# A one-core Trainium2 layer kernel: GpSimd adds two biases at other moments, the second in 512-column parts

## The chip, the cores and the metric

The kernel runs on one core of one Trainium2 chip (trn2). The metric is the device time of one execution in microseconds (us). Three executions of the kernel before took 604.24, 604.63 and 603.14 us; their median is 604.24 us.

A core has five engines that run their own instruction streams and meet through semaphores: TensorE (PE in the profile, its weight loads PEld), VectorE (DVE), ScalarE (ACT), GpSimd (POOL) and SyncE (SP). Here SP starts nearly all transfers. SBUF is the on-chip memory that all of them use, PSUM the memory that TensorE writes its results to.

## The reference

The input is `x`, two sequences of 128 tokens with 2048 features. Three residual steps follow, each on the layer norm of what stands in `x`:

```python
x = x + xattn(layernorm(x), ctx)         # both operands rounded to 8-bit levels, then one matmul
x = x + attn(layernorm(x), ...)          # 32 heads of 64: softmax(q k^T / 8) v, then @ attn_ow + attn_ob
x = x + ffn(layernorm(x), ...)           # below
# ffn: probs = softmax(y @ W_router.T), the best 2 of 8 experts, weights scaled to sum 1 -> combine
#      h = y @ A.T (16 numbers for each expert), hw = h * combine
#      out = y @ W_base.T + b_base + (hw @ B) * 2
```

Two vectors of 2048 numbers matter here: the **output bias** `attn_ob`, which belongs to the second step's result and so must be in `x` before the third layer norm is taken of it, and the **base bias** `b_base`, which belongs to the third step and so must not be in `x` before the third layer norm has read it.

## The kernel before, in words

The token state `x` stays in SBUF as `x[128 tokens, b, 2048]`, with b the sequence (0 or 1). A weight matrix comes from memory in pieces of 1 MB: piece j (0 to 3) of chunk w holds a quarter of the contraction for 512 output columns. SP loads a piece into `raw[:, j]`. ACT rounds it into `w_hi` (line 387, `split` of the scalar block), DVE writes the remainder `raw - w_hi` into `w_lo` (line 685, `split` of the vector block), and PE multiplies three times, hi by hi, hi by lo and lo by hi, so that the product keeps float32 accuracy (line 950, `tokens_piece`, with tokens as rows; line 969, `features_product`, with features as rows). Chunks are numbered in the order in which they are used: w 0 to 11 are v, q, k and then q, k, v of the further groups of heads; w 12 to 15 (`OW0` + n) are the output projection; w 16 (`BASE0`) is base chunk 0; w 17 (`LORA`) holds the expert matrices A with the router; w 18 to 20 (`LORA` + 1 to 3) are base chunks 1 to 3. `split(w, j)` below names the two instructions by chunk and piece. A ready piece raises `w_ready`, a used one `w_used`.

Each engine works through a list written out by hand, in order: whatever stands behind a waiting instruction on an engine waits too.

- **Layer norm.** DVE takes statistics of x by 512 columns, then `normalise(b)` (line 551) writes `xn` and raises `normalised`. The count is 1 and 2 after the second layer norm (sequences 0 and 1), and 3 and 4 after the third. PE turns `xn` by 16 transposes (line 913, `turn_xn`) into PSUM, ACT copies the result to `xT_hi` in four instructions (line 335, `xT_round`), and DVE subtracts to `xT_lo` in four (line 627, `xT_rest`, reading PSUM and `xT_hi`) and raises `xT_ready`.
- **Around the third layer norm.** PE does the last output chunk (w 15) first for sequence 0, then for sequence 1, with the transposes of sequence 0 between pieces 2 and 3 of sequence 1. Meanwhile DVE has, in this order: `normalise(0)`, `split(16, 0)`, `split(16, 1)`, the four `xT_rest` of sequence 0, then the update of x for the last columns of sequence 1 (line 780), statistics, `split(16, 2)`, `normalise(1)`, `split(16, 3)`, and `xT_rest` of sequence 1. PE begins base chunk 0 for sequence 0 only when `xT_ready` has reached 12, that is, after the fourth `xT_rest` of sequence 0.
- **The router.** PE does chunk 17 (line 1139), DVE takes the top 2 of 8 and multiplies `h` by the weights (line 861), which raises `hw_ready` once for each sequence. Behind it DVE has `split(19, 0)`, then two small instructions that bring the transposed `hw` from PSUM (lines 866 and 868), then `split(19, 1)` and `split(19, 2)`, then `out_update(0)`.
- **The end.** `out_update(c)` (line 876) adds the finished sum of 512 columns in PSUM to x, for both sequences, and raises `out_ready`. There are two pairs of PSUM banks for four chunks, so PE waits for `out_ready` 2 (`out_update(0)` done) before it starts base chunk 2 (w 19), and for `out_ready` 4 before base chunk 3. SP stores each part of x once it is updated.
- **POOL.** After some constants at the start, POOL loads the v bias and the output bias into `rows` by its own queue (lines 270 and 271), adds the output bias to both sequences of x, each once `normalised` has counted that sequence's second layer norm (line 275), loads the expert matrix B over the output bias (line 278), waits until the last v has been stored, loads the base bias (line 280), and adds it to x, each sequence once its third layer norm has been taken (line 284). All four additions are of 128 x 2048 float32 numbers in place. DVE waits for the output bias before the first update of the output projection, and for `bias_added` 4 before `out_update(0)`.

Of the kernel before, what the change touches and what calls it, by code (L numbers as in the profile page):

```python
# [17 lines left out]
B, T, D = 2, 128, 2048  # L18
# [7 lines left out]
CH = D // COLS  # L26
PIECES = 4
# [18 lines left out]
def perceiver_layer(nc, x_in, ctx_pieces, quant_in, qkv_pieces, qk_bias_in, v_bias_in, ow_pieces, ob_in,  # L46
# [3 lines left out]
    ALU = mybir.AluOpType  # L50
# [3 lines left out]
    with ctx:  # L54
        def sb(name, shape, dt=fp32):
            return ctx.enter_context(nc.sbuf_tensor(name, shape, dt))

        def sem(name):
            return ctx.enter_context(nc.semaphore(name))


        x = sb("x", [P, B, D])
# [27 lines left out]
        rows = sb("rows", [P, 2, D])  # L90
# [61 lines left out]
        normalised = sem("normalised")  # L152
# [5 lines left out]
        w_used = sem("w_used")  # L158
# [15 lines left out]
        bias_added = sem("bias_added")  # L174
# [6 lines left out]
        hw_ready = sem("hw_ready")  # L181
# [18 lines left out]
        def columns(n):  # L200

            return bass.ds(n * COLS, COLS)
# [52 lines left out]
        @block.gpsimd  # L255
        def _(pool):
            pool.memset(rows[:, :, :].rearrange("p a n -> p (a n)").bitcast(fp16), BASE16).then_inc(ctx_clear, 1)
            pool.memset(ident_h[:, :], 0.0).then_inc(ident_zero, 1)
            pool.memset(ident[:, :], 0.0).then_inc(ident_zero, 1)
            pool.memset(ones_h[:, :], 1.0).then_inc(constants, 1)  # L260
            for e in range(EXPERTS):
                ins = pool.memset(expert_ids[:, e:e + 1], float(e))
            ins.then_inc(constants, 1)
            pool.wait_ge(ident_zero, 2)
            for m in (ident_h, ident):
                pool.affine_select(out=m[:, :], in_=m[:, :], compare_op=ALU.not_equal, fill=1.0, base=0,
                                   pattern=[[-1, P]], channel_multiplier=1).then_inc(constants, 1)

            pool.wait_ge(ctx_used, CTX_PIECES)
            pool.dma_start(rows[:, 0, :], v_bias_in.partition_broadcast(P)).then_inc(row_in[0], 16)  # L270
            pool.dma_start(rows[:, 1, :], ob_in.partition_broadcast(P)).then_inc(row_in[1], 16)
            pool.wait_ge(row_in[1], 16)
            for b in range(B):
                pool.wait_ge(normalised, b + 1)
                pool.tensor_tensor(x[:, b, :], x[:, b, :], rows[:, 1, :], ALU.add).then_inc(bias_added, 1)

            pool.wait_ge(bias_added, B)
            pool.dma_start(expert_b, expert_b_in).then_inc(row_in[1], 16)
            pool.wait_ge(v_stored, B * GROUPS)
            pool.dma_start(rows[:, 0, :], base_bias_in.partition_broadcast(P)).then_inc(row_in[0], 16)  # L280
            pool.wait_ge(row_in[0], 32)
            for b in range(B):
                pool.wait_ge(normalised, B + b + 1)
                pool.tensor_tensor(x[:, b, :], x[:, b, :], rows[:, 0, :], ALU.add).then_inc(bias_added, 1)


        @block.scalar
# [239 lines left out]
        def _(dve):  # L527
# [343 lines left out]

            def out_update(c, bank):
                for b in range(B):
                    dve.wait_ge(out_summed, B * c + b + 1)
                    xc = x[:, b, c * COLS:(c + 1) * COLS]
                    dve.tensor_tensor(xc, xc, ps[:, bank + b, :], ALU.add).then_inc(out_ready, 1)

            dve.wait_ge(bias_added, 2 * B)
            out_update(0, SET_B)
            split(LORA + 2, 3)  # L880
            out_update(1, SET_A)
            for j in range(PIECES):
                split(LORA + 3, j)
            out_update(2, SET_B)
            out_update(3, SET_A)

# [337 lines left out]
```

## Time and profile before

| | us |
|---|---|
| median of three executions | 604.24 (603.14 to 604.63) |
| the profiled execution, its time | 606.48 |
| its span in the trace | 604.7 |
| PE busy in the span | 561.2 |
| DVE busy | 323.9 |
| ACT busy | 270.7 |
| POOL busy | 32.4 |

The mean granted clock of TensorE in that execution was 0.988 of full. The time of an execution stands 1.78 us above the span of the same execution (606.48 - 604.7), and the profiled one stands 2.24 us above the median of the three.

How to read it: the "chain that ended last" is followed back from the last instruction, at each step to what released it or to the instruction before it on its engine; what is on the chain sets the time. "Issue" in it is time in which the engine waited for nothing that the profile shows. A line of a timeline gives start, duration, engine, line of the kernel, operation, tiles written and read, shape, how many instructions were merged, and in brackets the idle time before them with what ended it. The duration of a DVE or POOL instruction includes time in which it stood in the engine and could not proceed.

### The profile page before, as it was taken

How to read it: one execution, taken by the hardware profiler on the slowest of the kernel's cores; microseconds unless marked ns; L12 is line 12 of the kernel's file. 1: busy time of each engine (PE TensorE's matmuls, PEld its weight loads, DVE VectorE, ACT ScalarE, POOL GpSimd, SP SyncE). 2: the span in 40 equal slices, each digit the busy share in tenths (PEclk: the TensorE clock that was granted, in tenths of full speed). 3: DMA queues.
4: the chain of work that ended last, by engine and by line, in shares of the span. 5: the costliest groups of instructions: out<-in, count | busy, mean ns of one | idle time of the engine just before them, and what ended most of it. 6: DMA issues, size and time to landing. Idle time of an engine off the chain costs nothing.

```text
span 604.7 us, 8560 instructions
## 1 busy us (share of the span) xinstructions
PE 561.2 (93%) x3450; PEld 472.1 (78%) x3450; DVE 323.9 (54%) x412; ACT 270.7 (45%) x335; POOL 32.4 (5%) x26
## 2 busy tenths in 40 slices
PE   0698875999999999999999999999999979999997
PEld 0343423899999998999989999888888868988886
DVE  4475567373456434564346633476095596397330
ACT  2686555253365434654346544345253352452310
POOL 5000000700000000000000000000000034000000
PEclk9999997999999999999999999999999989999999
DMA  8999999685454345534545345464166311776310
GB/s 327 422 420 422 421 422 416 245 310 185 166 180 166 140 163 186 208 139 141 188 169 196 139 156 192 174 242 148 62 247 242 137 38 37 279 277 234 115 36 35
DMA packets 19033, 127.32 MB, mean 211 GB/s; under 512 B 2368, under 2 KB 2368, under 8 KB 3904
## 3 DMA queue, kind: packets, MB, share of 16 engines
q1 hardware_dynamic: 18432, 122.78, 53.7%
q0 software_dynamic: 576, 4.19, 1.8%
q8 instruction: 18, 0.29, 0.2%
q14 instruction: 7, 0.06, 0.0%
HBM read 124.86 MB, written 2.10 MB: 210 GB/s over the span
## 4 chain that ended last, share of the span: by engine, by line
PE 84%; DMA 11%; DVE 2%; issue 1%; ACT 1%; SPq 0%; DVEq 0%; ACTq 0%
PE ps L950 44%; PE ps L969 31%; DMA ctx_raw<-ctx_pieces 8%; DMA raw<-qkv_pieces 3%; PE ps L899 2%; PE ps L1028 1%; PE ps L1051 1%; PE ps L1139 1%; PE ps L1038 1%; PE ps L1153 1%; DVE rows L597 1%; PE ps L913 1%; DVE w_lo L685 0%; SPq L211 0%; ACT soft L309 0%
## 5 line engine op out<-in xcount | busy, mean ns | idle before, releaser
L685 DVE TENSOR_TENSOR w_lo<-raw,w_hi 128x2048 fp32r<-128x2048 f32 x80 | 186.7, 2344 | 175.6 <-ACT w_hi L387 175.6
L387 ACT ACTIVATE w_hi<-raw 128x2048 fp32r<-128x2048 f32 (+1 forms) x84 | 155.8, 1859 | 193.3 <-PE ps L950 115.9
L969 PE MATMUL ps<-xT_hi,w_hi 128*128 128x256 f32 x512 | 146.5, 286 | 0.0
L969 PE MATMUL ps<-xT_lo,w_hi 128*128 128x256 f32 x512 | 144.8, 283 | 0.0
L969 PE MATMUL ps<-xT_hi,w_lo 128*128 128x256 f32 x512 | 144.8, 283 | 0.0
L950 PE MATMUL ps<-w_hi,xT_hi 128*128 128x512 f32 x256 | 102.5, 400 | 9.5 <-DVE w_lo L685 6.1
L950 PE MATMUL ps<-w_lo,xT_hi 128*128 128x512 f32 x256 | 101.6, 397 | 0.0
L950 PE MATMUL ps<-w_hi,xT_lo 128*128 128x512 f32 x256 | 101.6, 397 | 0.0
L969 PEld LDWEIGHTS ps<-xT_hi,w_hi 128*128 128x128 f32 x512 | 98.1, 192 | 1.3 <-issue 0.5
L969 PEld LDWEIGHTS ps<-xT_lo,w_hi 128*128 128x128 f32 x512 | 98.2, 192 | 0.0
L969 PEld LDWEIGHTS ps<-xT_hi,w_lo 128*128 128x128 f32 x512 | 98.2, 192 | 0.0
L950 PEld LDWEIGHTS ps<-w_hi,xT_hi 128*128 128x128 f32 x256 | 49.4, 193 | 20.5 <-issue 10.4
L899 PE MATMUL ps<-rows,soft 128*128 128x512 f16 x128 | 49.9, 390 | 10.5 <-ACT rows L320 8.8
L950 PEld LDWEIGHTS ps<-w_hi,xT_lo 128*128 128x128 f32 x256 | 49.2, 192 | 10.6
L950 PEld LDWEIGHTS ps<-w_lo,xT_hi 128*128 128x128 f32 x256 | 49.5, 193 | 10.1
L950 PE MATMUL ps<-w_hi,attT_hi 128*128 128x512 f32 x128 | 50.5, 395 | 0.0
L950 PE MATMUL ps<-w_hi,attT_lo 128*128 128x512 f32 x128 | 49.9, 390 | 0.0
L950 PE MATMUL ps<-w_lo,attT_hi 128*128 128x512 f32 x128 | 49.8, 389 | 0.0
L899 PE MATMUL ps<-rows,ones_h 128*128 128x512 f16 x128 | 49.8, 389 | 0.0
L320 ACT ACTIVATE rows<-ctx_raw,quant,inv_s 128x2048 uint8<-128x2048 f32 x16 | 33.5, 2094 | 23.3 <-DMA ctx_raw<-ctx_pieces 19.6
L597 DVE TENSOR_SCALAR rows<-ctx_raw,inv_s,quant 128x2048 uint8<-128x2048 f32 x16 | 21.6, 1348 | 31.5 <-DMA ctx_raw<-ctx_pieces 25.2
L899 PEld LDWEIGHTS ps<-rows,soft 128*128 128x128 f16 x128 | 12.8, 100 | 30.9 <-ACT rows L320 7.7
(115 smaller groups left out, 451.8 us busy)
## 6 DMA issues: line engine op xcount, KB each, us to landing
raw<-qkv_pieces SPq DMA_DIRECT2D x48, 1024.0 KB, 4.8
ctx_raw<-ctx_pieces SPq DMA_DIRECT2D x32, 1024.0 KB, 17.8
raw<-ow_pieces SPq DMA_DIRECT2D x16, 1024.0 KB, 4.8
raw<-base_pieces SPq DMA_DIRECT2D x16, 1024.0 KB, 4.9
x<-x_in SPq DMA_DIRECT2D x2, 1024.0 KB, 10.5
out<-x SPq DMA_DIRECT2D x8, 256.0 KB, 4.5
raw<-aw_pieces SPq DMA_DIRECT2D x4, 272.0 KB, 2.8
rows<-v_bias_in POOLq DMA_DIRECT2D x1, 1024.0 KB, 8.8
```

What stands on the lines that cost most here:

```text
L320: act.activation(ctx_bytes[:, j, :, 0], ctx_raw[:, ctx_slot(c, j), :], ACT.Identity, scale=inv_s2[:, 0:1], bias=quant[:, 3:4]).then_inc(ct ...
L387: act.activation(dst, src, ACT.Copy).then_inc(w_hi_ready, 1)
L597: dve.tensor_scalar(ctx_bytes[:, j, :, 0], ctx_raw[:, ctx_slot(c, j), :], inv_s2[:, 0:1], quant[:, 3:4], ALU.mult, ALU.add).then_inc(ctx_o ...
L685: dve.tensor_tensor(dst, src, hi, ALU.subtract).then_inc(w_ready, 1)
L899: ins = pe.matmul(ps[:, bank, :], lhsT, moving, start=kt == 0, stop=kt == KT - 1)
L913: ins = pe.transpose(ps[:, 4 + i, t * P:(t + 1) * P], xn[:, kt * P:(kt + 1) * P], ident[:, :])
L950: ins = pe.matmul(ps[:, first_bank + b, :], a[:, kt, tok], w[:, j, cols], start=kt == 0 and n == 0, stop=closes and kt == KT - 1 and n == 2)
L969: ins = pe.matmul(ps[:, bank + t // 2, 256 * (t % 2):256 * (t % 2) + 256], wp[:, j, cols], a[:, kt, :], start=kt == 0 and n == 0 and t % 2 ...
L1028: ins = pe.matmul(ps[:, SCORES + odd, t * T:(t + 1) * T], qT[r, t, tok], kT[r, t, tok], start=True, stop=True)
L1038: ins = pe.transpose(ps[:, PROBST, t * T:(t + 1) * T], probs[:, q % 2, t * T:(t + 1) * T], ident[:, :])
L1051: ins = pe.matmul(ps[HD * odd:HD * (odd + 1), ATT, t * T:(t + 1) * T], v[:, b, head * HD:(head + 1) * HD], probsT[:, odd, t * T:(t + 1) * ...
L1139: ins = pe.matmul(ps[:, 4 + b, 0:2 * AW], a[:, kt, b * T:(b + 1) * T], w_hi[:, j, k * 2 * AW:(k + 1) * 2 * AW], start=kt == 0 and n == 0, ...
```

## The change

In POOL's list, both additions of the output bias now wait for both layer norms (`normalised` 2, written `B`) and for `w_used` 8, which is reached when PE has finished chunk 1, the first q chunk. The base bias is added after both third layer norms (`normalised` 4) and after `hw_ready` 2, in eight instructions of 128 x 512 in the order of the columns, each of which raises `bias_added`. `out_update(c)` for sequence b waits for `bias_added` 3 + 2c + b, where the one wait for 4 stood before it.

```diff
             pool.wait_ge(row_in[1], 16)
+
+            pool.wait_ge(normalised, B)
+            pool.wait_ge(w_used, PIECES * (1 + 1))
             for b in range(B):
-                pool.wait_ge(normalised, b + 1)
                 pool.tensor_tensor(x[:, b, :], x[:, b, :], rows[:, 1, :], ALU.add).then_inc(bias_added, 1)
 
             pool.wait_ge(bias_added, B)
@@
             pool.wait_ge(row_in[0], 32)
-            for b in range(B):
-                pool.wait_ge(normalised, B + b + 1)
-                pool.tensor_tensor(x[:, b, :], x[:, b, :], rows[:, 0, :], ALU.add).then_inc(bias_added, 1)
+
+            pool.wait_ge(normalised, 2 * B)
+            pool.wait_ge(hw_ready, B)
+            for n in range(CH):
+                for b in range(B):
+                    xc = x[:, b, columns(n)]
+                    pool.tensor_tensor(xc, xc, rows[:, 0, columns(n)], ALU.add).then_inc(bias_added, 1)
@@
             def out_update(c, bank):
                 for b in range(B):
+                    dve.wait_ge(bias_added, B + B * c + b + 1)
                     dve.wait_ge(out_summed, B * c + b + 1)
                     xc = x[:, b, c * COLS:(c + 1) * COLS]
                     dve.tensor_tensor(xc, xc, ps[:, bank + b, :], ALU.add).then_inc(out_ready, 1)
 
-            dve.wait_ge(bias_added, 2 * B)
             out_update(0, SET_B)
```

## Rows read from the trace of the kernel before

**Rows 1.** The page's chain that ended last, summed by engine, share of the span.

```profile
PE 84%; DMA 11%; DVE 2%; issue 1%; ACT 1%; SPq 0%; DVEq 0%; ACTq 0%
```

**Rows 2.** The chain in order of time, some stretches: start us, us, what.

```profile
126.17 46.08 PE ps L969 x384
...
492.26 3.39 issue
495.65 11.05 PE ps L950 x36
...
508.45 13.62 PE ps L950 x60
...
546.67 5.49 PE ps L950 x24
552.16 2.72 PE ps L1153 x12
554.88 5.21 PE ps L950 x23
```

**Rows 3.** Engines by stretch around the third layer norm; PEclk is the granted clock.

```profile
492.26:495.62 3.36, 0.00 (x1) 0.00 (x0) 3.36 (x6) 1.91 (x1) 0.00 (x0) 0.83 0.47 141
495.62:501.00 5.38, 5.35 (x13) 4.22 (x14) 5.14 (x10) 0.20 (x1) 0.00 (x0) 0.50 0.09 15
```

**Rows 4.** Timeline of POOL.

```profile
8.40 0.29 POOL L266 TENSOR_SCALAR_AFFINE_SELECT ident_h<-ident_h 128x128 f16<-128x128 f16 x1
...
106.83 10.55 POOL L275 TENSOR_TENSOR x<-x,rows 128x2048 f32<-128x2048 f32 x2 [11.67 <-DMA rows<-ob_in]
...
484.21 4.60 POOL L284 TENSOR_TENSOR x<-x,rows 128x2048 f32<-128x2048 f32 x1 [85.45 <-DVE group L551]
501.79 6.57 POOL L284 TENSOR_TENSOR x<-x,rows 128x2048 f32<-128x2048 f32 x1 [12.98 <-DVE group L551]
```

**Rows 5.** Timeline of DVE around the third layer norm, asked for in short windows.

```profile
484.37 6.58 DVE L685 TENSOR_TENSOR w_lo<-raw,w_hi 128x2048 fp32r<-128x2048 f32 x1 [0.32 <-ACT w_hi L387]
490.88 2.28 DVE L685 TENSOR_TENSOR w_lo<-raw,w_hi 128x2048 fp32r<-128x2048 f32 x1
493.08 2.47 DVE L627 TENSOR_TENSOR xT_lo<-ps,xT_hi 128x512 fp32r<-128x512 f32 x4
...
501.62 2.28 DVE L685 TENSOR_TENSOR w_lo<-raw,w_hi 128x2048 fp32r<-128x2048 f32 x1
507.80 2.48 DVE L627 TENSOR_TENSOR xT_lo<-ps,xT_hi 128x512 fp32r<-128x512 f32 x4 [3.90 <-ACT xT_hi L335]
```

**Rows 6.** Timeline of ACT in the same stretch.

```profile
485.14 1.92 ACT L387 ACTIVATE w_hi<-raw 128x2048 fp32r<-128x2048 f32 x1 [0.80 <-PE ps L950]
488.24 2.07 ACT L335 ACTIVATE xT_hi<-ps 128x512 fp32r<-128x512 f32 x4 [1.18 <-PE ps L913]
```

**Rows 7.** Timeline of DVE after the first q chunk.

```profile
152.64 2.29 DVE L685 TENSOR_TENSOR w_lo<-raw,w_hi 128x2048 fp32r<-128x2048 f32 x1 [4.86 <-ACT w_hi L387]
157.01 2.29 DVE L685 TENSOR_TENSOR w_lo<-raw,w_hi 128x2048 fp32r<-128x2048 f32 x1 [2.08 <-ACT w_hi L387]
```

**Rows 8.** The page's DMA issues: median us from issue to landing.

```profile
rows<-expert_b_in POOLq DMA_DIRECT2D x1, 1024.0 KB, 5.1
```

**Rows 9.** Timeline of DVE after the router.

```profile
543.35 2.29 DVE L685 TENSOR_TENSOR w_lo<-raw,w_hi 128x2048 fp32r<-128x2048 f32 x1
546.71 0.42 DVE L866 CAST attT_lo<-ps 128x256 fp32r<-128x256 f32 x1 [1.07 <-PE ps L1161]
547.17 0.42 DVE L868 TENSOR_TENSOR attT_lo<-ps,attT_lo 128x256 fp32r<-128x256 f32 x1
547.51 4.48 DVE L685 TENSOR_TENSOR w_lo<-raw,w_hi 128x2048 fp32r<-128x2048 f32 x2
552.94 1.30 DVE L876 TENSOR_TENSOR x<-x,ps 128x512 f32<-128x512 f32 x2 [0.95 <-PE ps L1153]
554.20 2.29 DVE L685 TENSOR_TENSOR w_lo<-raw,w_hi 128x2048 fp32r<-128x2048 f32 x1
```

**Rows 10.** Timeline of ACT after the router.

```profile
546.83 1.92 ACT L387 ACTIVATE w_hi<-raw 128x2048 fp32r<-128x2048 f32 x1 [3.81 <-PE ps L950]
```

## The prediction, made before the changed kernel was run

> **What bounds the kernel now.** I read the page's chain first. TensorE is 84% of it and transfers 11% [rows 1], so POOL's work can matter only where it holds up something that PE needs. Then the chain in order of time, in search of places where PE isn't working. From 126 us on there is one, at 492.26: "issue", 3.39 us [rows 2]. The profile names no releaser, so the code has to: PE there stands before base chunk 0 and waits for the fourth `xT_rest` of sequence 0. The timeline of DVE bears that out: the four run from 493.08 for 2.47 us, to 495.55, and PE starts at 495.65 [rows 2, 5].
>
> Why is `xT_rest` late? Two splits stand before it. The one at 490.88 took 2.28 us, the one at 484.37 took 6.58 us, for the same shape [rows 5]. POOL's timeline has the rest: its base-bias addition ran from 484.21 for 4.60 us, to 488.81 [rows 4]. The split ended at 490.95, 2.14 us after it: it started 0.16 us behind POOL and did nothing until POOL was done. The mirror image is at 501.62. There the split was first and took its usual 2.28, to 503.90; POOL began at 501.79 and took 6.57, to 508.36, which is 4.46 after the split's end [rows 4, 5]. So an addition on POOL and a split exclude each other for whole instructions, and the second to come waits. `xT_rest`, which reads one operand from PSUM, took 2.48 us for four at 507.80, of which 0.56 us lay beside POOL, against 2.47 alone [rows 5]: it doesn't take part.
>
> The stall has a second price. The granted clock was 0.83 over the stall and 0.50, the lower of the two levels (1.2 GHz), from 495.62 to 501 [rows 3]. PE had done nothing for 3.39 us before. The 36 matmuls behind it took 11.05 us; at the 13.62 us for 60 of the stretch after (0.227 each) they take 8.17 [rows 2]. That is 2.88 us more.
>
> **The change part by part.**
>
> *The base bias leaves the third layer norm.* Without POOL, the split at 484.37 ends at about 486.65. The next needs ACT's half, done at 487.06 [rows 6], and so runs to 487.10 + 2.28 = 489.38. The `xT_rest` needs ACT's four copies, from 488.24 to 490.31 [rows 6]; the first of them is long there at 489.38, so 489.38 + 2.47 = 491.85. PE is through with its own work at 492.26 [rows 2]: 0.4 us to spare. The stall of 3.39 goes, and with it the 2.88 at the lower clock: -6.27. What is late next is the second sequence. The x update of sequence 1 follows PE's end at 492.3 instead of 495.47, some 3.1 us earlier, so `normalise(1)` ends near 498.6 and `split(16, 3)`, at 501.62 before, ends near 500.8. PE wants the first after 36 matmuls, at 492.1 + 8.2 = 500.3, and the second after the transposes, at 502. Both hold by over 1 us.
>
> *The output bias moves behind the first q chunk.* At 106.83 it met no one on the path: PE shows no gap there. It now starts when chunk 1 ends. Chunks 1 and 2 are the 384 matmuls from 126.17 for 46.08 us, so at 126.17 + 23.04 = 149.2, and two additions of 4.60 last to 158.4 [rows 2, 4]. The split of 152.64, `split(2, 3)`, now meets them: it ends at 153.8 + 2.3 = 156.1 if it gets in between the two, and at 160.7 if not. The one of 157.01 follows, at 163 at worst [rows 7]. PE reaches piece 3 of chunk 2 at 149.2 + 3/4 of 23.04 = 166.5, and chunk 3 after 172. Worth nothing, with at least 5.8 us of cover; without it up to 4.6 would show. The load of B behind it on POOL's queue starts 41 us later and takes about 5.1 [rows 8]. It may put off a weight piece by as much; the piece whose load `split(2, 3)` releases is wanted after 172, from 161 + 5 + 5 = 171 at worst. B itself is wanted near 503. Nothing.
>
> *The base bias, in eight, behind the router.* (Times here are on the old clock, before the 6.27 is taken off.) `hw_ready` comes at 543.45. `split(19, 0)` has started at 543.35, so POOL's first addition works from 545.64 [rows 9]. No row has one of 128 x 512. A quarter of 4.60 is 1.15; with the 0.29 us of a small POOL instruction as a fixed part on top, 1.44 is the other end [rows 4]. I take 1.2, near the quarter, because the fixed part is in the 4.60 already. Eight make 9.6 us of POOL, and between 545.64 and the start of base chunk 2 DVE has two splits that exclude them. PE needs `out_update(0)`: it ran from 552.94 to 554.24, after 0.95 idle, and PE goes on at 554.88 [rows 2, 9]. DVE can be 0.95 + 0.64 = 1.6 us late before PE waits.
>
> Who gets in when both queue up? No row shows it; three orders are possible.
> - DVE keeps its turn over both splits: additions 1 and 2 end at 548.04, the splits (ACT's half of the second is there at 548.75 [rows 10]) at 552.5, `out_update(0)` on time. 0.
> - Turn by turn: split 548.04 to 550.28, addition 3 to 551.48, split to 553.72, `out_update(0)` to 555.02: PE 0.2 us late (0.1 at 1.15, 0.9 at 1.44).
> - POOL keeps its turn over all eight: this is the first rival below.
>
> I take 0.1, between the first two, since a waiting split stands in the engine already when POOL still has to begin its next instruction. `split(19, 3)` and those of chunk 20 meet additions 5 to 8, but are wanted 16 us later at the earliest (three pieces of 5.4 us). The eight waits on DVE fall while it is idle.
>
> The two instructions at 546.71 and 547.17 and `out_update` lie beside POOL too. No row has their forms beside it; the nearest, `xT_rest`, went on unhindered [rows 5]. The Trainium skill ("SBUF — State Buffer", "Who interferes with whom") goes further than that row: only a DVE instruction with two SBUF inputs or in a two-port mode meets GpSimd. By it these cost nothing.
>
> *Sum.* 606.48 - 6.27 + 0.1 = 600.3 in the profiled execution's own time. The median stands 2.24 below it: **598.1 us**.
>
> **The rivals.**
>
> *POOL holds on through all eight.* Additions 1 to 8 run from 545.64 to 555.2, the two splits to 559.7, `out_update(0)` to 561.0. PE stands for 6.2 us from 554.88 and then pays the lower clock again, 2.9 by the row of before. -6.27 + 9.1 = +2.8: 607.1, slower. It decides from the point at which DVE is over 1.6 us late. For it: nothing says that eight queued instructions release what one holds. Against: each is an instruction of its own, and the split is first in line when one ends. The skill's same section says that whoever issues first has the shared ports for the whole instruction; of a run of instructions it says nothing. The row of 484.37 agrees, for one instruction only. 10%.
>
> *Turn by turn, and `out_update` takes part.* Its first half then waits for addition 4 (to 554.9), its second for addition 5, and ends at 557.5: PE 2.6 us late, without or with part of a clock drop, 600.7 to 602. For it: no row has an addition that reads x first and PSUM second beside POOL. Against: `xT_rest`. 9%.
>
> *The stall stays in part.* The 0.4 us of cover at 492.26 fails, or something in the third layer norm other than POOL holds PE for some 2 us, and the clock falls after it: 602 to 604, no change that counts. Against: 6.58 - 2.28 = 4.30 is more than the whole 3.39. 6%.
>
> **How the numbers follow.** The forecast has 75%, its own range 597.2 to 599.2 (0 to 0.9 at the router, and the spread of the runs of before around their median). The second rival reaches to 602, so 597.0 to 602.0 leaves out the first rival and most of the third, and a tail of the forecast. 0.3% is 1.8 us, about what can be told from no change. Faster by more: forecast, nearly all of the second rival, 84%; within: 6%; slower: the first rival, 10%.
>
> **What would show it.** No "issue" of over 0.3 us near 492 in the chain, a granted clock of 1.00 there, and the split at 484.4 at 2.3 us. One split near 153 longer than 2.3 us, and no gap of PE before 172. After the router, POOL in eight parts of about 1.2 us with pieces of waiting, and one or both splits there longer by about one addition. Wrong, if PE waits over 1 us before base chunk 2 (the rivals), or if PE still stands at 492 with short splits before it.

## The result, and the profile after

The changed kernel took 599.81 us (599.22 to 600.20, 4 executions) against 604.23 us (603.14 to 604.63, 4 executions): ratio 0.9922, 95% interval 0.9899 to 0.9945. It is 4.4 us faster where 6.1 us were forecast; 599.8 lies in the range, 1.7 us above the forecast time. The profiled execution took 599.22 us with a span of 597.4. Lines from 277 on have moved by 2 to 6 in the changed kernel: 685 is 691, 627 is 633, 950 is 956, 913 is 919, 1153 is 1159, 876 is 883.

The chain in order of time, from the third layer norm to the last chunks (start us, us, what):

```profile
486.53 1.75 PE ps L919 x16
488.28 10.91 PE ps L956 x48
499.19 1.75 PE ps L919 x16
500.94 13.62 PE ps L956 x60
514.55 8.05 PE ps L1145 x64
522.61 16.34 PE ps L956 x72
538.94 0.22 PE ps L1167 x2
539.16 5.49 PE ps L956 x24
544.65 2.72 PE ps L1159 x12
547.37 21.93 PE ps L956 x96
```

Between the two groups of transposes stood 12 matmuls, 3.39 us of issue and 36 matmuls in 11.05 us before [rows 2]. Now it is one piece, 48 matmuls in 10.91 us, 0.227 each: no stall, no lower clock. The piece of 60 matmuls starts at 500.94 instead of 508.45. Of these 7.51 us, 1.23 had been there at 126 us already (the chain reaches the first q chunk at 124.94 instead of 126.17). That part is not shown to come from the change: in five profiles of the kernel before it lies anywhere from 125.05 to 126.38 (below). 6.28 is the third layer norm, against 6.27 forecast. The 96 matmuls after the router take 21.93 us in the chain, and 21.76 in the profile of before: 0.17 us more.

DVE in the third layer norm of the changed kernel:

```profile
483.14 2.29 DVE L691 TENSOR_TENSOR w_lo<-raw,w_hi 128x2048 fp32r<-128x2048 f32 x1 [0.32 <-ACT w_hi L393]
485.85 2.29 DVE L691 TENSOR_TENSOR w_lo<-raw,w_hi 128x2048 fp32r<-128x2048 f32 x1 [0.42 <-ACT w_hi L393]
488.06 2.48 DVE L633 TENSOR_TENSOR xT_lo<-ps,xT_hi 128x512 fp32r<-128x512 f32 x4
491.06 0.69 DVE L786 TENSOR_TENSOR x<-x,ps 128x512 f32<-128x512 f32 x1 [0.52 <-PE ps L956]
```

The split that took 6.58 us [rows 5] takes 2.29, the four `xT_rest` end at 490.54, and now DVE waits for PE (0.52 us) where PE waited for DVE.

The two places to which POOL's work moved, POOL first, then DVE:

```profile
148.16 11.26 POOL L277 TENSOR_TENSOR x<-x,rows 128x2048 f32<-128x2048 f32 x2 [53.26 <-PE ps L975]
...
536.11 18.16 POOL L290 TENSOR_TENSOR x<-x,rows 128x512 f32<-128x512 f32 x8 [138.59 <-DVE soft L867]
```

```profile
151.42 3.52 DVE L691 TENSOR_TENSOR w_lo<-raw,w_hi 128x2048 fp32r<-128x2048 f32 x1 [4.87 <-ACT w_hi L393]
155.78 5.79 DVE L691 TENSOR_TENSOR w_lo<-raw,w_hi 128x2048 fp32r<-128x2048 f32 x1 [0.85 <-ACT w_hi L393]
...
540.00 2.68 DVE L691 TENSOR_TENSOR w_lo<-raw,w_hi 128x2048 fp32r<-128x2048 f32 x1
542.60 3.37 DVE L691 TENSOR_TENSOR w_lo<-raw,w_hi 128x2048 fp32r<-128x2048 f32 x1
545.90 1.27 DVE L883 TENSOR_TENSOR x<-x,ps 128x512 f32<-128x512 f32 x2
547.09 2.28 DVE L691 TENSOR_TENSOR w_lo<-raw,w_hi 128x2048 fp32r<-128x2048 f32 x1
```

At both, splits and additions take turns. At 151.42 a split waits 1.2 us for addition 1, gets in, and addition 2 waits for it; the next split waits 3.5 us for addition 2. PE wants these pieces after 165, and the chain has no gap there (384 matmuls from 124.94 in 46.08 us, to the hundredth as before). After the router, the first split of 540.00 waits 0.4 us, the second 1.1, and the first output update ends at 547.17, 0.20 us before the chain has PE at its next chunk (547.37), where it was 0.64 us before [rows 2, 9]. An experiment below bears out that this costs PE the 0.17 us. The eight parts are spread over 18.2 us, because they wait for splits too.

### The profile page after: what moved, and what is told of

Read it like the earlier page. It is cut to its first block, busy times and chain, and to the rows that moved or that the text cites. A ratio compares the mean times of both kernels' runs of the same rounds, so it can differ in the third digit from the quotient of the medians.

```text
span 597.4 us, 8573 instructions
## 1 busy us (share of the span) xinstructions
PE 558.0 (93%) x3450; PEld 469.8 (79%) x3450; DVE 325.8 (55%) x412; ACT 270.7 (45%) x335; POOL 40.1 (7%) x32
## 4 chain that ended last, share of the span: by engine, by line
PE 87%; DMA 9%; DVE 2%; ACT 1%; SPq 0%; issue 0%; DVEq 0%; ACTq 0%
PE ps L956 44%; PE ps L975 31%; DMA ctx_raw<-ctx_pieces 5%; PE ps L905 5%; DMA raw<-qkv_pieces 3%; PE ps L1034 1%; PE ps L1057 1%; PE ps L1145 1%; PE ps L1044 1%; PE ps L1159 1%; PE ps L919 1%; DVE rows L603 1%; DVE w_lo L691 0%; SPq L211 0%; ACT soft L315 0%; PE ps L927 0%
## 5 line engine op out<-in xcount | busy, mean ns | idle before, releaser
L691 DVE TENSOR_TENSOR w_lo<-raw,w_hi 128x2048 fp32r<-128x2048 f32 x80 | 188.7, 2368 | 171.1 <-ACT w_hi L393 171.1
L956 PE MATMUL ps<-w_hi,xT_hi 128*128 128x512 f32 x256 | 100.9, 394 | 6.1 <-DVE w_lo L691 6.1
L956 PE MATMUL ps<-w_lo,xT_hi 128*128 128x512 f32 x256 | 100.3, 392 | 0.0
L956 PE MATMUL ps<-w_hi,xT_lo 128*128 128x512 f32 x256 | 100.1, 391 | 0.0
```

The costliest lines, as they stand in the source:

```text
L691: dve.tensor_tensor(dst, src, hi, ALU.subtract).then_inc(w_ready, 1)
L956: ins = pe.matmul(ps[:, first_bank + b, :], a[:, kt, tok], w[:, j, cols], start=kt == 0 and n == 0, stop=closes and kt == KT - 1 and n == 2)
```

## The experiments

The theory: an addition on POOL and a split on DVE exclude each other for whole instructions and take turns; the gain is the stall before base chunk 0 with what the clock adds. Its rivals: part of the gain comes from the output bias; the router's moment or the cut in eight are what matters; POOL keeps its turn. Open from the start was why 4.4 and not 6.1 us. Each ratio is against executions of the kernel before that ran beside the kernel in question. The first profile of before had a mean granted clock of 0.988; the mean clock of every execution is known, and so the first run is that kernel again.

**The kernel before, again, and three more profiles of it**

> The kernel before, unchanged, run again. The stall before base chunk 0 cost 3.39 us in the profiled execution and the lower clock behind it 2.88, and that execution was 2.24 us above the median. Theory A (the lower clock does not follow the stall in every execution, or for as long): the executions differ in their mean granted clock, and those at the median stand near 0.990 or above where the profiled one had 0.988; the profile is then an expensive one. Theory B (the clock drop is in every execution and the difference lies in the first 126 us, where transfers set the pace): the mean clock is 0.988 in all, and spans differ by 1 to 2 us at the same clock. Ratio to the kernel before 1.000 in both.

> The kernel before, unchanged, for one more profile of it. Of 36 executions with the kernel before, some have a mean clock of 0.994 and a span of 601.5, many 0.991 and 602.6, some 0.988 and 604.7. Theory: the stall of 3.4 us is the same in all, and what differs is how long the lower clock lasts behind it. A profile of the class 0.991 then has the 36 matmuls behind the stall at about 9.5 us (8.4 without a drop, 11.05 in the first profile). Rival: the middle class has its lower clock elsewhere, in the first 110 us for instance.

> As the run before it: one more profile of the unchanged kernel, for the class of mean clock that it falls in. Same expectations: 36 matmuls behind the stall in 8.4, about 9.5 or 11.05 us as the mean clock is 0.994, 0.991 or 0.988, and a stall of 3.4 us in each.

> As the two before it, a third look: the same stall of 3.4 us, and 36 matmuls behind it in a time that goes with the mean clock of the execution.

Twelve executions took 603.04 to 606.20 us, median 603.49, ratio 0.9982 (0.9969 to 0.9995): the same program, and yet under 1 by its interval. Seven of the twelve were without a clock drop, against 11 of the 47 executions that stood beside the other runs; so a difference of 0.2% between kernels with this stall says nothing. Together these are 59 executions of the kernel before. By mean granted clock they fall into three classes:

```
mean clock      executions   span, us (lowest to highest, mean)
0.994               18       601.3 to 601.7   601.5
0.990, 0.991        30       602.3 to 603.0   602.6
0.985, 0.988        11       604.2 to 604.9   604.6
```

The profile of this run (606.20 us, clock 0.988) has a stall of 3.39 us and 11.05 us for the 36 matmuls, as the first one had. The three further profiles fell into all three classes: 606.84 us (clock 0.985), 603.44 (0.994) and 604.36 (0.991). The chain around the stall in the second of them (no lower clock):

```profile
491.82 3.38 issue
495.21 8.45 PE ps L950 x36
503.65 1.75 PE ps L913 x16
```

and in the third:

```profile
491.14 3.38 issue
494.52 10.05 PE ps L950 x36
504.57 1.75 PE ps L913 x16
```

In the one at 0.985 it was 3.38 and 11.20. The stall is the same in all of them; the 36 matmuls behind it take 8.45, 10.05 or 11.05 to 11.20 us. The stretches of the third, with the granted clock as the third number from the end:

```profile
491.00:494.50 3.50, 0.14 (x1) 0.01 (x1) 3.50 (x6) 1.91 (x1) 0.00 (x0) 1.00 0.49 155
494.50:496.00 1.50, 1.48 (x6) 1.22 (x7) 1.43 (x3) 0.00 (x0) 0.00 (x0) 0.87 0.00 0
496.00:498.00 2.00, 2.00 (x7) 1.51 (x6) 1.97 (x3) 0.20 (x1) 0.00 (x0) 0.50 0.03 8
498.00:500.00 2.00, 2.00 (x8) 1.63 (x7) 1.86 (x6) 0.00 (x0) 0.00 (x0) 0.74 0.31 55
```

In this execution the clock was still at 1.00 through the idle time and fell to the lower level only when PE was at work again, for some 3.3 us. In the first profile it had fallen within the stall and stayed low until 501 [rows 3]. So theory A holds for the stall: with the same 3.4 us of idle time, the matmuls behind it lose 0, 1.6 or 2.6 to 2.8 us against the 8.43 of a profile without a drop (below).

Theory B is right in part. The chain reaches the first q chunk at 126.17, 125.89, 126.38, 125.72 and 125.05 us in the five profiles, and most of that spread is in the first 24 matmuls of the kernel's v chunk, here in the first profile and in the third further one:

```profile
99.75 8.34 PE ps L950 x24
```

```profile
99.55 7.40 PE ps L950 x24
```

The granted clock is 0.50 there after idle time in both, and back at 1.00 near 105.3 us in the first, near 103.1 in the other. The changed kernel's profile has the short form (7.37 us). The two parts add up: in each of these five profiles the span is 475.9 us (within 0.06) plus the start of the first q chunk plus what the 36 matmuls lost. Of the 2.12 us between the first profile (606.48) and the one nearest the median (604.36), 1.00 is the drop behind the stall and 1.12 stands before 126 us. The table's distances between the classes, 1.1 and 3.1 us, hold both parts. By the rows alone the drop costs (30 x 1.6 + 11 x 2.7) / 59 = 1.3 us in the mean, if every execution of a class is like its profiles; the class in the middle has only one. And the profile on which the sum was built was one of the 11. Why the same idle time costs nothing in one execution and 2.6 us in the next stays open.

**Each half of the change alone**

```diff
 # only the base bias moved: the output bias as before
-            pool.wait_ge(normalised, B)
-            pool.wait_ge(w_used, PIECES * (1 + 1))
             for b in range(B):
+                pool.wait_ge(normalised, b + 1)
```

> Only the base bias is moved and cut in eight; the output bias is added where it was before. My theory: the whole gain is here, so this runs like the changed kernel, ratio to before 0.992 (599.8 us), and the chain has no issue before base chunk 0. Rival: part of the gain comes from the output bias leaving the time of the first splits near 107 us; then the ratio is 0.994 or more.

600.00 us (599.26 to 600.25), ratio 0.9919 (0.9903 to 0.9934). The same as with both halves.

> Only the output bias is moved behind the first q chunk; the base bias stays at the third layer norm. My theory: no change, ratio 1.000 within 0.1%, with the stall of 3.4 us and the split of 6.6 us still there. Rival (the early addition cost something that the chain does not show): 0.998 or less.

This is the kernel before with the first half of the change only. 604.46 us (603.01 to 607.33), ratio 1.001 (0.9993 to 1.0027): nothing. Its profile has the issue of 3.38 us, and it was one without a clock drop (36 matmuls in 8.43). The early output bias cost nothing that could be told from no change.

**The base bias whole, behind the router**

```diff
-            pool.wait_ge(normalised, 2 * B)
             pool.wait_ge(hw_ready, B)
-            for n in range(CH):
-                for b in range(B):
-                    xc = x[:, b, columns(n)]
-                    pool.tensor_tensor(xc, xc, rows[:, 0, columns(n)], ALU.add).then_inc(bias_added, 1)
+            for b in range(B):
+                pool.wait_ge(normalised, B + b + 1)
+                pool.tensor_tensor(x[:, b, :], x[:, b, :], rows[:, 0, :], ALU.add).then_inc(bias_added, 1)
...
-                    dve.wait_ge(bias_added, B + B * c + b + 1)
...
+            dve.wait_ge(bias_added, 2 * B)
             out_update(0, SET_B)
```

The edits of this run and of the next four are shown against the changed kernel.

> The changed kernel, but the base bias behind the router as two whole additions of 2048 columns, each 4.5 us of work, and DVE waits for both before its first output update. My theory (an addition and a split exclude each other for whole instructions, and they take turns): addition 1 from 538.1 to 542.6, a split, addition 2 to 549.4, a split to 551.6, the output update to 552.9, so PE stands 5.5 us before base chunk 2 and pays about 2.9 us at the lower clock: 8.4 us over the changed kernel, 608 us, ratio to before 1.006. Without the clock drop 605.3, ratio 1.002. Rival (the moment matters, not the cut in eight): like the changed kernel, 600 us, ratio 0.992.

607.14 us (606.30 to 608.59), ratio 1.0043 (1.0028 to 1.0059): slower than before. POOL and DVE after the router:

```profile
536.75 13.12 POOL L287 TENSOR_TENSOR x<-x,rows 128x2048 f32<-128x2048 f32 x2 [138.55 <-DVE soft L864]
```

```profile
540.68 4.75 DVE L688 TENSOR_TENSOR w_lo<-raw,w_hi 128x2048 fp32r<-128x2048 f32 x1
...
545.36 6.66 DVE L688 TENSOR_TENSOR w_lo<-raw,w_hi 128x2048 fp32r<-128x2048 f32 x1
...
551.95 1.27 DVE L879 TENSOR_TENSOR x<-x,ps 128x512 f32<-128x512 f32 x2
```

The first split waits for the rest of addition 1 (2.5 us), the second for all of addition 2 (4.4 us), and the output update comes at 551.95. In the chain the 96 matmuls behind it start at 553.27 and take 24.48 us instead of 21.76, where PE was through at 548.1: a stall of 5.2 us (5.5 expected) and 2.7 us of lower clock (2.9). All eight executions had a mean clock of 0.989, so the drop seems to have come every time. The time lies 7.3 us over the changed kernel, where 8.4 were expected. The cut in eight is what makes the router's moment usable.

**The base bias in eight, at its old place**

```diff
-            pool.wait_ge(normalised, 2 * B)
-            pool.wait_ge(hw_ready, B)
-            for n in range(CH):
-                for b in range(B):
+            for b in range(B):
+                pool.wait_ge(normalised, B + b + 1)
+                for n in range(CH):
                     xc = x[:, b, columns(n)]
                     pool.tensor_tensor(xc, xc, rows[:, 0, columns(n)], ALU.add).then_inc(bias_added, 1)
...
-                    dve.wait_ge(bias_added, B + B * c + b + 1)
...
+            dve.wait_ge(bias_added, B + CH * B)
             out_update(0, SET_B)
```

> The base bias in eight parts of 512 columns, but at its old place: four as soon as the third layer norm of each sequence is taken. DVE waits for all eight before its first output update. My theory (they take turns with the splits, part by part): the split at 483.1 waits about 1.0 us for part 1, the next about 0.5 us for part 2, the four remainders of the turned x end at 492.2, and PE, done at 491.0, stands 1.2 us; that is 1.0 us over the changed kernel, 600.8 us, ratio to before 0.994. An idle stretch of 1.2 us does not lower the clock: mean 0.994 in every execution. Rival (POOL holds on through its four parts): stall of 3.4 us as before, ratio 1.000.

600.76 us (600.44 to 601.21), ratio 0.9937 (0.9922 to 0.9953). Its two splits and the chain:

```profile
483.48 3.27 DVE L689 TENSOR_TENSOR w_lo<-raw,w_hi 128x2048 fp32r<-128x2048 f32 x1 [0.32 <-ACT w_hi L391]
...
486.66 3.36 DVE L689 TENSOR_TENSOR w_lo<-raw,w_hi 128x2048 fp32r<-128x2048 f32 x1
```

```profile
491.37 1.15 issue
492.52 8.43 PE ps L954 x36
```

Each split waits 1.0 to 1.1 us for one part and then gets in (for the second, 0.5 was expected); the stall is 1.15 us where 1.2 were expected, and the mean clock was 0.993 or 0.994 in all five. Cutting the addition alone would have brought 3.7 of the 4.4 us, at the old place.

**The base bias whole, after both third layer norms**

```diff
-            pool.wait_ge(normalised, 2 * B)
-            pool.wait_ge(hw_ready, B)
-            for n in range(CH):
-                for b in range(B):
-                    xc = x[:, b, columns(n)]
-                    pool.tensor_tensor(xc, xc, rows[:, 0, columns(n)], ALU.add).then_inc(bias_added, 1)
+            for b in range(B):
+                pool.wait_ge(normalised, 2 * B)
+                pool.tensor_tensor(x[:, b, :], x[:, b, :], rows[:, 0, :], ALU.add).then_inc(bias_added, 1)
...
-                    dve.wait_ge(bias_added, B + B * c + b + 1)
...
+            dve.wait_ge(bias_added, 2 * B)
             out_update(0, SET_B)
```

> The base bias as two whole additions, both as soon as both third layer norms are taken; no wait for the router and no cut in eight. My theory: additions from 499.5 to 504.0 and from 506.3 to 510.8, each taking turns with splits that PE wants only from 514.6 on, so no stall anywhere; what matters is only that sequence 0's addition leaves the time of the first two splits. Like the changed kernel less its 0.17 us before base chunk 2: ratio 0.992, mean clock 0.994. Rival (the router's moment is needed because the splits of the A matrices have little cover): a stall near 514, ratio 0.995 or more.

599.46 us (598.95 to 599.73), ratio 0.9913 (0.9897 to 0.9928), the lowest median of all, though its interval and the changed kernel's overlap. One split of the A matrices waited 3.3 us (4.01 instead of 0.72), and PE did not notice:

```profile
507.64 4.01 DVE L687 TENSOR_TENSOR w_hi<-raw,w_hi 128x544 fp32r<-128x544 f32 x1 [1.04 <-ACT w_hi L389]
```

```profile
488.74 10.91 PE ps L952 x48
499.65 1.75 PE ps L915 x16
501.40 13.62 PE ps L952 x60
515.01 8.05 PE ps L1141 x64
```

Neither the router's moment nor the cut is needed; it is enough that sequence 0's addition waits for sequence 1's layer norm.

**The floor, and the 0.17 us**

```diff
-                    xc = x[:, b, columns(n)]
-                    pool.tensor_tensor(xc, xc, rows[:, 0, columns(n)], ALU.add).then_inc(bias_added, 1)
+                    xc = soft[:, 3, 8 * (2 * n + b):8 * (2 * n + b) + 8]
+                    pool.memset(xc, 0.0).then_inc(bias_added, 1)
```

> The changed kernel with the base bias left out: POOL writes eight numbers per part into an unused place in SBUF instead of adding. The floor of what moving the base bias can bring. My theory: the changed kernel pays 0.17 us for its POOL additions, so this is at 599.6 us, ratio 0.9915 to 0.992. Rival (the additions beside PE and the transfers cost something that the chain does not show): 1 us or more under the changed kernel, ratio 0.990.

This kernel leaves the base bias out. 599.86 us (599.35 to 600.00), ratio 0.9918 (0.9903 to 0.9933): no faster than the changed kernel, which is at the floor as far as the times can tell.

```diff
             for n in range(CH):
+                if n == 1:
+                    pool.wait_ge(out_ready, 2)
```

> The changed kernel, but parts 3 to 8 of the base bias wait for the first output update of both sequences. My theory: the two splits behind the router meet only parts 1 and 2; the second of them is 2.3 us again instead of 3.4, the first output update starts 0.8 us earlier, and the 96 matmuls behind it take 21.76 us in the chain instead of 21.93. 599.6 us, too small a difference to see in the times; ratio 0.992. Rival: the 0.17 us there has another cause and stays.

599.70 us (599.10 to 600.39), ratio 0.9920 (0.9905 to 0.9935). The second split behind the router took 2.28 us, the first output update started at 545.49 (0.4 us earlier, not 0.8, since it then waits for PE), and the 96 matmuls took 21.76: the 0.17 us was the wait for part 3 of the addition. It is too small for the times. One of the six executions had a mean clock of 0.990, at a span of 598.6 us beside 598.5 for two at 0.993: the mean clock alone does not show that a drop lay on the chain.

**POOL works, but reads nothing**

```diff
-                pool.tensor_tensor(x[:, b, :], x[:, b, :], rows[:, 0, :], ALU.add).then_inc(bias_added, 1)
+                pool.memset(rows[:, 0, :].bitcast(fp16), 0.0).then_inc(bias_added, 1)
+                pool.wait_ge(bias_added, B + b + 1)
```

This edit is against the kernel before; it leaves the base bias out.

> The kernel before with the base bias left out: in the place of each of its two additions, POOL fills the 128 x 4096 two-byte numbers of the bias row in SBUF with zeros, which reads nothing and takes about 3.5 us by the first memset of the page (6.9 us for 128 x 8192). Theory A (a split, which reads two operands from SBUF, excludes only POOL work that reads SBUF): the split at 483.4 takes 2.3 us, no stall before base chunk 0, mean clock 0.994, like the changed kernel: 599.7 us, ratio to before 0.992. Theory B (any POOL instruction in SBUF excludes a split): the split takes about 5.6 us, PE stands about 2.4 us, 602.2 us, ratio 0.996.

599.77 us (598.94 to 600.14), ratio 0.9913 (0.9892 to 0.9933). POOL and DVE:

```profile
483.86 3.51 POOL L284 MEMSET rows<- 128x4096 f16 x1 [85.42 <-DVE group L552]
```

```profile
484.06 2.29 DVE L686 TENSOR_TENSOR w_lo<-raw,w_hi 128x2048 fp32r<-128x2048 f32 x1 [0.32 <-ACT w_hi L388]
486.77 2.29 DVE L686 TENSOR_TENSOR w_lo<-raw,w_hi 128x2048 fp32r<-128x2048 f32 x1 [0.42 <-ACT w_hi L388]
```

POOL was at work from 483.86 to 487.37, at the very place of the old addition, and neither split waited. So it isn't POOL's activity as such that stops the split; an addition, which reads SBUF, does. The fill differs from the addition in its operation, its number type and the tile that it writes as well, and no run here separates these. The Trainium skill ("SBUF — State Buffer", "Who interferes with whom") puts it down to the reading: a DVE instruction with two SBUF inputs contends with a GpSimd instruction that reads SBUF, not with one that only writes it. Both cases agree with it here, 6.58 us against 2.29.

## Why the prediction was right in its steps and 1.7 us off

- **What bounds the kernel, and why the split is late.** Right. With the addition away (the changed kernel), or with a fill that reads nothing in its place, the split is 2.29 us and the stall is gone.
- **The cover behind the stall.** Right: DVE was through 0.5 us before PE (0.4 forecast), and sequence 1 did not stall.
- **The output bias.** Right: worth nothing, alone 1.001. Its splits waited and had their cover; two of them waited (1.2 and 3.5 us) where one was expected to.
- **The base bias behind the router.** Right in order and size. Turn by turn, 0.17 us (0.1 taken; 0.2 was worked out for this order). An addition of 512 columns that waits for nothing shows 1.27 to 1.30 us, not 1.2.
- **The first rival, POOL keeps its turn.** Fell, three times over: splits got in between two additions near 152, between parts in the kernel with eight at the old place, and between the two whole ones behind the router. A price near the rival's 607.1 was seen where two whole additions stood (607.14), but by turns and with a stall of 5.2 us.
- **`out_update` takes part.** Fell: in the changed kernel it took 1.27 us for two while POOL was at work.
- **The term that was mis-sized: "with it the 2.88 at the lower clock".** The clock drop of the one profiled execution was taken for a property of the kernel. Of the 2.88 us, 0.26 is there in every execution with the stall (36 matmuls in 8.43 us after it against 8.17 without), and the drop itself costs 1.3 us in the mean of the 59 executions: 1.6 in place of 2.88. So 3.4 + 0.3 + 1.3 - 0.2 = 4.8 us; the mean of the 59 less the mean of the changed kernel is 604.5 - 599.8 = 4.7, and the medians lie 4.4 apart.
- **"The median stands 2.24 below it".** This offset was carried over to the changed kernel as if it were the same there. Against the profile nearest the median, 1.0 of it is the drop, which a kernel without the stall does not have behind it, and 1.1 is the time at which the first q chunk begins, which varies in both kernels. The changed kernel's profiled execution (599.22) has the early start and lies 0.6 us on the other side of its median. That the offset was of the size of the 2.88 was a sign that the execution was an expensive one, and it stood in the working.
- **The range.** 599.81 lies above the forecast's own range (597.2 to 599.2). It is inside 597.0 to 602.0 because that range had been widened for the second rival, which did not come about; that the time fell inside is partly luck.

## What to carry to other kernels

Look on POOL's timeline for an addition that starts just before a DVE instruction that takes far longer than its usual time. Where both read two operands from SBUF, as here, they excluded each other, and then it matters that POOL's instruction is short or at a moment when DVE's work has cover. Here it was enough that sequence 0's addition also waits for sequence 1's layer norm.

When the profiled execution lies well off the median, find out what it paid for before its numbers are put into a sum. A term that occurs in some executions only enters with its share, and the offset from profile to median is not carried over to a kernel that no longer has the term.

## What the runs showed of the hardware that was not expected

- An idle stretch of PE of 3.38 to 3.39 us, in six profiles of kernels with it, was followed by matmuls at the lower clock that lost 0, 1.6 or 2.6 to 2.8 us against 8.43; the clock was low for 0, about 3.3 or about 6.8 us in all. In three of the six it had been at full through the whole stretch, and one of these still lost 1.6 us behind it. An idle stretch of 1.15 us cost nothing in its profile, and the mean clock was 0.993 or 0.994 in five executions of five. One of 5.2 us cost 2.7 us in the profile, with the same mean clock, 0.989, in eight of eight.
- In all five profiles of the kernel before, the clock was at its lower level when PE began at about 99.6 us after idle time, and came back at moments from 103.1 to 105.9 us; the 24 matmuls there took 7.40 to 8.60 us.
- When additions on POOL and splits on DVE queue up, they take turns, one instruction each, also where the next addition was ready when the last one ended.
- DVE additions with one operand in PSUM, and a copy from PSUM, kept their usual times (0.68, 0.42 us) beside POOL's additions.
